# A two-layer vision transformer: another order of blocks at the end of each attention half, constant products at the opening, loads and small jobs reordered

### What does this kernel compute?

```python
h = tokens(x)                                     # patches @ W_lin.T + b_lin, class token, positions
h = h + attention_causal(layernorm(h))            # 16 heads of 64
h = h + ffn(layernorm(h))                         # 256 -> 1024 -> 256, fixed-point GELU by linear pieces
h = h + attention(layernorm(h))                   # 16 heads of 64, with bias
h = h + experts(layernorm(h))                     # 8 dense experts 256 -> 1024 -> 256, gated by logits
                                                  # that reach the k-th smallest of all
```

### What was edited?

- In the last unit of a half, where blocks are due and no output projection is, all query and key blocks stand in front of the value products of the unit before, not only the first. ScalarE moves them in the same order. The low part of the output of the unit before is taken by VectorE one unit later, behind the second row maxima.
- TensorE opens with 28 products of a constant 128 x 128 matrix with itself, whose result isn't used.
- The first half of chunk 0's pixels is loaded ahead of the second half of the embedding weights; four small loads stand one piece later.
- VectorE takes the sums of the embedding per 128 rows of width, between the low parts, and the second layer norm step of chunk 0 is split around one of them.
- In the first feed-forward part a layer-norm mean comes two hidden blocks later, two down projections one block later, and the low quarters of the last weight behind the last output additions.

```diff
+        def values_last(u):
+            p, n = place_in_half(u) if u < NUNIT else (0, 0)
+            return p == n - 1 and len(qk_blocks(u)) > 0 and out_due(u) is None
+
+        def blocks_first(u):
+            if out_due(u) is not None:
+                return 0
+            return len(qk_blocks(u)) if values_last(u) else 1
...
                 if i == 0:
+                    n, w0 = KF // 2, CHUNKS[0][1]
                     sp.dma_start(w_half(dst, 0), w_half(src, 0)).then_inc(w_in, 16)
+                    sp.dma_start(x0_half(piece_raw(1), 0).rearrange("p (k n) -> p k n", k=n),
+                                 x[:, 0:n, 0:w0]).then_inc(x0_in, 16)
                     dst, src = w_half(dst, 1), w_half(src, 1)
                 if i == 1:
                     n = KF // 2
-                    sp.dma_start(x0_half(dst, 0).rearrange("p (k n) -> p k n", k=n), src[:, 0:n, :]).then_inc(x0_in, 16)
...
                 if i == 1:
                     sp.dma_start(prm[:, :], small).then_inc(small_in, 16)
+                if i == 2:
                     sp.dma_start(ident[:, :], ident_in).then_inc(mats_in, 16)
...
-                        for i in blocks[:1]:
+                        for i in blocks[:blocks_first(u)]:
                             project_qk(i)
                     if 0 <= u - 1 < NUNIT:
                         values(u - 1)
...
-                    for i in blocks[0 if due is not None else 1:]:
+                    for i in blocks[blocks_first(u):]:
                         project_qk(i)
...
+            pe.wait_ge(consts, 1)
+            for _ in range(28):
+                pe.matmul(BO[0][:, 0:P], mean_w[:, :], mean_w[:, :], start=True, stop=True)
             pe.wait_ge(w_low, 1)
...
                 ff_up1(s)
-                if (c, m) == (0, KH - 1):
+                if (c, m) == (1, 1):
                     mean(1, 3)
                 if (c, m) == (1, 4):
                     variance(1, 3)
-                if c >= 1 and m == 5:
+                if c >= 1 and m == (5 if c == NC - 1 else 6):
                     ff_down(c - 1, 0)
...
-                    n = 0 if due is not None else 1
+                    n = blocks_first(u)
                     for i in blocks[:n]:
                         move_q(i)
...
+            dve.wait_ge(params, 3)
+            set_h(0, 0)
             low_part(2)
-            dve.wait_ge(params, 3)
-            set_h(0)
+            set_h(0, 1)
             low_part(3)
+            set_h(1, 0)
             center(0, 0)
-            set_h(1)
+            set_h(1, 1)
             low_part(4)
-            finish(0, 0)
-            set_h(2)
+            root = newton(0, 0)
+            set_h(2, 0)
+            apply(0, 0, root)
+            set_h(2, 1)
             low_part(FIRST_W)
-            set_h(3)
+            set_h(3, 0)
+            set_h(3, 1)
             low_part(FIRST_W + 1)
...
                         row_max(2 * u + 1)
+                    if u >= 1 and values_last(u - 1):
+                        low_out(u - 2)
...
-                    if 0 <= u - 1 < NUNIT:
+                    if 0 <= u - 1 < NUNIT and not values_last(u):
                         low_out(u - 1)
...
+            for dc in range(KD):
+                ff_out1(NC - 1, dc)
             for k in range(SPLITS):
                 low_quarter(FIRST_W + 7, k)
-            for dc in range(KD):
-                ff_out1(NC - 1, dc)
```

More of the change, by code:

```diff
@@ L851, in _ @@
             embed(1, 0)
-            pe.wait_ge(consts, 1)
             mean(0, 0)
@@ L1151, in low_quarter, with set_h @@
                                         ALU.subtract).then_inc(dve_split if k == SPLITS - 1 else dve_part, 1)
-            def set_h(c):
-                for dc in range(KD):
[L1155 to L1163, removed]
+            def set_h(c, dc):
+                dve.wait_ge(emb_mm, KD * c + dc + 1)
+                for g in GROUPS[c]:
+                    ni = NTOK[g] // TOK
+                    a = g * GW - CHUNKS[c][0]
+                    ins = nc.vector.tensor_tensor(
+                        h[:, dc, cols(g)].rearrange("p (i n) -> p i n", n=TOK),
+                        BD[dc][:, a:a + NTOK[g]].rearrange("p (i n) -> p i n", n=TOK),
+                        addT[:, dc:dc + 1, :].to_broadcast([P, ni, TOK]), ALU.add)
+                ins.then_inc(h_set, 1)
             def center(n, c):
```

### What does the profiler show before the change?

One profiled execution on the slowest core, in us unless ns is written; L12 is line 12 of the kernel. 1 busy time (PEld: TensorE's weight loads), 2 busy tenths in 40 slices (PEclk: granted clock), 3 DMA queues, 4 the chain that ended last, 5 costly groups with the idle time before them and its releaser, 6 DMA issues.

```text
span 952.9 us, 19008 instructions
## 1 busy us (share of the span) xinstructions
PE 918.3 (96%) x7017; PEld 853.0 (90%) x7017; DVE 593.0 (62%) x1858; ACT 559.5 (59%) x1571; POOL 155.1 (16%) x173
## 2 busy tenths in 40 slices
PE   6999999999998999999999999999999999999998
PEld 6877888888877878888879999999999999999998
DVE  4677585858999674777666787644364534554333
ACT  4676465647665764756654645665566646575452
POOL 0242121211000221222210000711111101111012
PEclk9999999999999999999999999999999999999999
DMA  9310000001100210000002011102020111100001
GB/s 331 133 46 2 1 2 1 2 2 45 45 1 4 87 45 2 1 1 1 2 9 82 2 45 67 67 1 90 1 89 2 45 45 46 45 1 1 1 14 39
DMA packets 8800, 34.44 MB, mean 36 GB/s; under 512 B 642, under 2 KB 5122, under 8 KB 5380
## 3 DMA queue, kind: packets, MB, share of 16 engines
q1 hardware_dynamic: 8708, 33.23, 9.6%
HBM read 32.00 MB, written 1.22 MB: 35 GB/s over the span
## 4 chain that ended last, share of the span: by engine, by line
PE 48%; issue 33%; DVE 9%; POOL 6%; ACT 3%; DMA 1%; POOLq 0%; SPq 0%; DVEq 0%; ACTq 0%
PE D L576 17%; PE O L576 11%; POOL h L360 4%; PE T L757 4%; PE S L746 4%; PE O L771 4%; PE S L576 3%; PE D L598 2%; PE O L692 1%; DVE probsT L1325 1%; DVE wslot L1150 1%; POOL h L372 1%; PE T L634 1%; PE T L621 1%; DVE xc L1206 1%
## 5 line engine op out<-in xcount | busy, mean ns | idle before, releaser
L1568 DVE TENSOR_TENSOR hid<-work,hid 128x300 fp32r<-128x300 f32 (+1 forms) x256 | 136.7, 561 | 177.8 <-ACT hid L1122 177.7
L576 PE MATMUL O<-hid,wslot 128*128 128x300 f32 (+3 forms) x1680 | 239.9, 301 | 0.0
L576 PEld LDWEIGHTS O<-hid,wslot 128*128 128x128 f32 x1680 | 232.5, 188 | 0.6
L576 PE MATMUL D<-xn,wslot 128*128 128x300 f32 (+3 forms) x1368 | 220.8, 307 | 0.0
L576 PEld LDWEIGHTS D<-xn,wslot 128*128 128x128 f32 x1368 | 197.5, 189 | 3.7
L1118 ACT ACTIVATE work<-D,prm 128x300 f32<-128x300 f32 (+1 forms) x128 | 66.5, 520 | 167.4 <-PE D L576 166.9
L1013 ACT ACTIVATE probs<-probs,negmax 111x111 f32<-111x111 f32 (+1 forms) x352 | 130.4, 372 | 36.2 <-DVE negmax L1310 36.2
L555 POOL TENSOR_TENSOR probs<-probs,rsum 111x444 f32<-111x444 f32 (+1 forms) x88 | 81.0, 921 | 365.9 <-DVE rsum L1318 365.9
L576 PE MATMUL S<-xn,wslot 128*128 128x300 f32 (+3 forms) x864 | 134.9, 303 | 0.0
L576 PEld LDWEIGHTS S<-xn,wslot 128*128 128x128 f32 x864 | 124.3, 190 | 0.1
L1310 DVE CUSTOM_DVE_ANT_0 probs<-S,maska 111x111 f32<-111x111 f32 (+1 forms) x352 | 73.1, 263 | 60.0 <-PE S L746 60.0
(11 more groups left out here) (176 smaller groups left out, 1181.5 us busy)
## 6 DMA issues: line engine op xcount, KB each, us to landing
raw<-in_moe SPq DMA_DIRECT2D x16, 1024.0 KB, 4.8
raw<-in_attn SPq DMA_DIRECT2D x7, 1024.0 KB, 4.9
work<-in_x SPq DMA_DIRECT2D x2, 1008.0 KB, 8.3
w2f<-in_attn SPq DMA_DIRECT2D x1, 1024.0 KB, 12.4
raw<-in_ffn SPq DMA_DIRECT2D x1, 1024.0 KB, 4.8
w2f<-in_ffn SPq DMA_DIRECT2D x1, 1024.0 KB, 4.9
raw<-in_x SPq DMA_DIRECT2D x2, 504.0 KB, 5.4
out<-h SPq DMA_DIRECT2D x3, 300.0 KB, 2.8
```

Source lines behind the costliest of these rows:

```text
L576: mm = pe.matmul(psum, a, b, start=(first and k == 0), stop=(k == 3 * n - 1))
L1568: nc.vector.tensor_tensor(moe_hid(s, 1), moe_g(s)[:, 0:w], moe_hid(s, 0).bitcast(F32), ALU.subtract).then_inc(m_hid, 1)
```

### How fast was the old version?

| | before |
|---|---|
| median of 3 runs | 953.76 us (953.26 to 953.96) |
| profiled execution | 954.82 us, span 952.9 us |
| TensorE busy | 918.3 us (96%) |
| VectorE busy | 593.0 us (62%) |
| ScalarE busy | 559.5 us (59%) |
| GpSimd busy | 155.1 us (16%) |
| chain that ended last | PE 48%, issue 33%, DVE 9%, POOL 6%, ACT 3% |

### Did it help?

The edit hardly moved the run time (-0.29%).

| | before | after |
|---|---|---|
| median of 20 runs each | 954.11 us | 952.37 us |
| profiled execution | 954.82 us, span 952.9 us | 952.87 us, span 951.1 us |
| TensorE busy | 918.3 us (96%) | 926.0 us (97%) |
| mean granted TensorE clock, profiled | 0.998 | 0.994 |

The ratio of after to before is 0.9971, 95% interval 0.9961 to 0.9981: faster by 1.7 us (0.3%) where 8.6 us were forecast. The 20 runs of the changed kernel stand in two groups with nothing between: 4 at 947.0 to 947.2 us with a mean clock of 0.999, and 16 at 952.1 to 953.1 us with 0.993 to 0.995. The groups are 5.3 us apart. One of the 20 runs of the kernel before took 1491.11 us, with no cause on record; its others took 953.2 to 955.5 us.

The account below looks back on a forecast made before the run. TensorE works 96% of the span, so only its waits and slow stretches could be won. Opening 1.6, half ends 4.5 and feed-forward 3.3 sum to 9.4 us, shaded a little: 945.2 us predicted, range 941.0 to 950.0.

Parts of the forecast that it names:

- all three terms of the sum: Gains of 1.6 us in the opening, 4.5 us at the half ends and 3.3 us in feed-forward, 9.4 us in all.
- Half ends: First scores of each half: 12 of 16 waits for ScalarE's copy go, 6.2 us; 4.5 us counted after paybacks.
- the unit behind was forecast to pay in 4 of 12 cases: New units without a layer-norm mean in front, 4 of 12, pay back most of the half-end gain.
- The forecast's rival: Moved low part delays every half's values, with constant products slow and ending after the data: about 957 us; slower 0.03.
- Opening: Start of kernel: constant products fill the wait, chunk 1's embedding starts right behind its low part (16.67 us); about 1.6 us.
- its strongest way to end slower: Opening's constant products run slowly throughout and end after the data, and the low part delays values: about 957 us; slower 0.03.
- Feed-forward: Reordering meets three TensorE waits: mean 1.8 us, output bank 1.3, down projection 1.2; 3.3 of 4.3 us counted.

### Why was the prediction wrong?

**Main cause.** The change saved about 7 us of the kernel's time, and a fall of TensorE's clock to half took 5.3 of them away again in most runs. The changed kernel took 947.1 us in the 4 of 20 runs whose mean clock was 0.999, and 952.4 us in the 16 with 0.993 to 0.995; before took 954.1 us. In the profile the clock stands at half for 10.2 us in the second attention, right after TensorE waited 0.97 us for the copy of the transposes and 0.53 us more before the values. The prediction looked for slow stretches in the opening only and had no term for a fall in the middle; its sum treated every wait as worth its own length. This missing term, a fall of the clock behind the waits that the new order makes, is the step that failed. Without the fall the kernel took 947.1 us, 1.9 us above the forecast of 945.2, as all three terms of the sum were too large: 9.4 us in the forecast, 6.5 us by the two profiles.

**What is shown of it.** With the old order at the half ends and all the rest changed, the kernel took 951.1 us and the clock never fell; with the new half ends alone it fell in 4 of 12 runs. With six constant products put into just these two waits the kernel took 947.3 us with no fall in 5 runs, against 16 of 20, and the next work started at the same times. With the same products two units earlier the fall came in 5 of 12. With the old order at that one half end it was gone again (0 of 5). So the long fall at this place doesn't come without those two waits, as far as 15 runs in three kernels show. They aren't enough: the same unit of the first layer has them too (0.97 and 0.53 us), and there the clock stayed up, in the same profile in which it fell in the second layer. With the new order at that half end alone, both waits stood in the trace and 1 run of 16 fell, against 28 of 52 in the four kernels with all half ends changed and the waits left open. What raises the share, the new waits at the other half ends or where the work then lies in time, stays open, as does why 16 of 20 runs of the changed kernel fell, and only a third to two fifths of the runs of the three kernels that differ from it elsewhere and have the same waits.

The Trainium skill, "TensorE: Matmul & The Clock Gate", part 1, says that TensorE's clock is gated between two levels by how busy the array has lately been, and under "A second HAM failure mode: psum-queue depth-cycling" that short idle times between groups of products can be enough to make it swing. The rows agree: those that don't straddle a change show 1.00 or 0.50, and waits of 1.0 and 0.5 us came before the fall. The same page, "TensorE: Matmul & The Clock Gate" in the Trainium skill, says in its part 1 that at the start of a kernel the number of products run slowly differs between runs, by the phase that the gate is in; the constant products of the opening, 8.45 to 9.33 us in eight profiles, agree, and the two groups of runs (4 and 16) are alike in kind. No run here shows the phase itself.

**Half ends (all query and key blocks ahead of the values), forecast 4.5 us, measured about 3.5: the mechanism right, two sizes off.** The waits of the scores went as forecast (8.3 us to 2.1). In five of the six half ends of the first layer the last unit became 0.8 us shorter, not 0.52, the first from 7.84 us (57.79 to 65.63) to 7.03 (57.26 to 64.29), and in the sixth 0.57 us; what makes the rest beyond the wait isn't shown. Against it, the unit behind was forecast to pay in 4 of 12 cases. In the first layer 4 of 6 such units paid, 0.6 to 0.7 us each, the first from 6.50 us to 7.22: in two of these four a layer-norm mean stood in front of the second transposes and was to shelter them, but did not, as VectorE carried a layer-norm step and the moved low part at once. The net was 1.75 us in the first layer and about 1.8 in the second without the fall, 3.5 us in all; with this part of the change alone the kernel took 951.2 us where no fall came, 3.3 us less than before. That this lies within a third of the forecast is luck in part: two errors offset each other. The forecast's rival, that the low part delays the values of every half, was half right: the values now wait for the copy 10 times, 2.9 us in all, where it was twice and 0.4 us, and in the first layer they do so behind the same 4 of 6 half ends, with the low part right ahead of that copy on VectorE. But its old place is no remedy, as putting it back there cost 18 us (970.6 us against 952.4).

**Opening, forecast 1.6 us, measured 0.54.** The prediction let the embedding of chunk 1 start right behind its low part. It read that as 16.67 us, but in the kernel before these products started only near 17.4 us, behind those of chunk 0, so that by this reading 0.7 us was to be had there and not 1.6. None of it came: they started at 17.46 us. The constant products ended 2.5 us after the first data was split (7.60 us), and the embedding started at 10.07 us instead of 8.92, which is a part of what the prediction had named as its strongest way to end slower. And the first sum now stands ahead of the low part in VectorE's queue and waits for embedding products. With the two swapped the first scores came 1.46 us earlier, but 0.81 us of this is an earlier end of the constant products in that execution; the order alone is worth about 0.65 us. The 0.54 us came from a place that the prediction didn't name, a wait of 0.43 us for VectorE's sum ahead of the last chunk's products, which is gone. The constant products did keep their promise on rate: 36 embedding products took 5.82 us.

**Feed-forward, forecast 3.3 us, measured 2.44, and 1.9 without the clock.** The waits for the mean (1.8 us) and for the bank (1.3 us) went. The one at the down projection stayed at 1.2 us with the projection one block later, and two new ones of 1.0 and 0.7 us came up for ScalarE. The 2.44 us also hold what the profiled execution of before lost to its own 3.4 us at half clock. That is less than half of 3.4: a profile without this fall, of the kernel before with one half end changed, takes 83.53 us for this part and not 84.04, and has a wait of 0.81 us for VectorE at 252.0 us that the profile with the fall lacks. So the fall cost 0.5 us and the waits gave 1.9 us. Opening and feed-forward alone, by medians on one chip, gave 3.4 us.

### What carries over to other kernels?

Where TensorE is 96% busy, two waits of 1.0 and 0.5 us can be followed by a loss of five: before trusting a small gain, look at the mean granted clock of every run and at the windows where it falls, and see which waits stand in front. A change that only shifts waits can bring a fall that wasn't there; unused products in exactly those waits were a free remedy here (no fall in 5 runs), and two units away they were none (5 falls in 12) and cost 3.5 us. When an item is moved on a second engine's queue, ask what it now waits for and what stands behind it. When two profiles differ by a microsecond, look where they part: here an opening that ran faster by itself made more than half of a gain.

### What did the runs show of the hardware that was not expected?

- Waits of 0.97 and 0.53 us within 3 us, on a TensorE otherwise 96% busy, came before 10.2 us at half clock, a loss of 4.7 us between two profiles and 5.3 us between the groups of runs. The same two waits came before no fall in the first layer of the same execution. A single wait of 1.8 us came before only 3.4 us at half, which cost 0.5 us, and waits of 1.56 and 0.25 us before 3.4 us in one kernel and before none in another.
- One and the same kernel fell in 16 of 20 runs and not in the others, with nothing between 947.2 and 952.1 us. The two traces that hold the long fall at this place have it behind the same two waits, though the work lay 1.46 us apart in time.
- In the opening the row of the granted clock shows 1.00 throughout, yet of the constant products, all alike, TensorE ran 21 instructions in the 4 us from 3 to 7 us and 29 in the 3 us behind, nearly twice the rate. In the execution with the low part of chunk 1 first the faster rate came at 5 us. So the 28 products took 8.45 to 9.33 us in eight profiles, and the embedding started right behind them each time, at 9.20 to 10.08 us.
